# Expert results added up in DRAM: two sums per token by accumulating scatters, each behind the scatter two slots back

## The chip, the cores and the metric

One core of a Trainium2 chip runs the kernel. The metric is the device time of one execution in microseconds (us).

## The reference

An audio tower layer on 8 sequences of 371 tokens (375 input frames, context 5) with 256 features: a convolution as one matrix product with normalisation, causal attention with 16 heads and residual, then a layer norm and a mixture of 16 experts, of which each token uses four, beside one shared expert.

```python
probs = softmax(xf @ gate_w.T)
top_w, top_idx = top_k(probs, 4)
top_w = top_w / sum(top_w)
h1 = einsum('td,ehd->teh', xf, w1); h3 = einsum('td,ehd->teh', xf, w3)
eout = einsum('teh,edh->ted', silu(h1) * h3, w2)
moe_out = einsum('ted,te->td', eout, combine)      # four non-zero weights per token
shared = silu(xf @ sw1.T) * (xf @ sw3.T) @ sw2.T
out = h + moe_out + shared
```

## The kernel before

**Steps.** The sequences go through a pipeline of steps s = -2 to 7: in step s sequence s+2 is convolved and projected, s+1 has its score maxima taken, s is attended to, and s-1 is routed to its experts. SyncE (the queue of nearly all loads and stores) splits Q and K over a scratch in DRAM each step and loads them back (L379 to L388). At the end of a step it stores the normalised token rows (`store_rows`, L394). In step 6 it also loads the expert weights (L368). Step 7 runs beside the first 24 slots of the expert stage.

**Routing.** A token row is 269 numbers wide: 256 features, four expert numbers, four weights, four places (`C_PLACE`) and one number `C_OUTSIDE`. GpSimd sends each row four times by an indirect DMA (`send`, L1444 to L1449) into the region of its expert in `expert_rows`. Rows of padding follow each region: their expert number is -2, and their `C_OUTSIDE` is B*T*TOPK, past the end of the results. Before, the place of a choice is 4*token + choice.

**Slots.** The expert stage works on 132 slots of 128 rows: 24 shared ones and 108 expert ones, in the list `ORDER` (18 shared slots first; six more among the later ones). For slot j SyncE loads 128 rows of `expert_rows` into one of 8 buffers (`load_slot`, L413), TensorE transposes them, makes the hidden units, transposes these and multiplies with w2 (L774, L788, L796, L802), ScalarE and VectorE work in between, and VectorE scales the result by its weight (`scale`, L1340). `places(j)` (L1317 to L1331) finds the weight (`factor`) and the place (`place_i`) of each row. It waits at L1327 until the scatter of eight slots back has landed (`result_sent[u]`).

**Scatter.** GpSimd comes to the expert stage after its last step (L1527). For each expert slot it waits for `y_scaled` and issues one indirect DMA that writes `scaled` (128 rows of 256 f32, 1 KB each) to its places in `results`, a DRAM tensor of four rows per token. Places outside are dropped by a bounds check. At twelve of the slots it also issues a late send (L1538). Scatters don't wait for one another.

**Tail.** SyncE waits for all scatters (L455). Then it loads one tile of 128 tokens after another, four rows each, 4 KB per token (`load`, L458, eight in flight). VectorE adds two and two (`pairs`, L1376), then the two sums (`choices`, L1381). GpSimd adds the residual (L1545), ScalarE's queue stores the tile (L990 to L993).

**Order.** Every engine runs its own program in order, and each wait is on a semaphore against a constant.

Of the kernel before, what the change touches and what calls it, by code (L numbers as in the profile page):

```python
# [25 lines left out]
E, HID, TOPK = 16, 128, 4  # L26
# [9 lines left out]
DEEP = 8  # L36
# [19 lines left out]
EPS = 1e-5  # L56
NEG = -1.0e30
ROUTE_OPS = 13

GATHERED, SUMMED = 8, 6  # L60
VW = 32

F32 = mybir.dt.float32
# [49 lines left out]
def sends_before(j):  # L113

    return sum(i < j and i % DEEP == j % DEEP for i in EXPERT_SLOTS)


def build(nc, xT_d, convw_d, vec_d, cols_d, qkb_d, wqkv_d, wo_d, gate_d, w13_d, w2_d, out_d):
    with ExitStack() as ctx:
        def sb(name, shape, dt=F32):  # L120
            return ctx.enter_context(nc.sbuf_tensor(name, shape, dt))
# [4 lines left out]
        def sem(name):  # L126
            return ctx.enter_context(nc.semaphore(name))
# [3 lines left out]

        expert_rows = nc.dram_tensor("expert_rows", (NE * REGION + 128, ROW), F32, kind="Internal").ap()

        results = nc.dram_tensor("results", (TOPK * (B * T + 128 - ROWS[-1]), D), F32, kind="Internal").ap()


        vec = sb("vec", [128, 6, D])
# [111 lines left out]
        scaled = sb("scaled", [128, DEEP, D])  # L249

        total = sb("total", [128, SUMMED, D])
        yc = sb("yc", [128, GATHERED, TOPK, D])
        pair_sum = sb("pair_sum", [128, 2, 2, D])
# [27 lines left out]
        position_ready, rows_sent, late_sent, pad_const, pad_sent, tail_sent = sem("position_ready"), sem("rows_sent"), sem("late_sent"), sem("pad_const"), sem("pad_sent"), sem("tail_sent")  # L281
# [10 lines left out]
        pair_ready, choice_ready, total_ready = sem("pair_ready"), sem("choice_ready"), sem("total_ready")  # L292
# [58 lines left out]
        def _(sp):  # L351
# [8 lines left out]
            def step(s, p, F, M, X, R):  # L360
                f, m = s + 2, s + 1
                if s == B - 2:
                    sp.wait_ge(v_mm_ready, NT * B)
                    sp.wait_ge(parts_ready, 4 * B)
                    sp.wait_ge(resid_ready, NT * B)
                    for half in range(2):
                        sp.wait_ge(qk_stored[half], 16 * B)
                    for c in range(KC):  # L368
                        sp.dma_start(w13[:, c], w13_d[:, c]).then_inc(w_in, 16)
                for half in range(2):  # L370
                    if M:
                        wait_apart(sp, evac["mt"], 2 * m + half + 1)
                        for i in range(PARTS):
                            sp.dma_start(Qs[1 - p][SROWS + i:SROWS + i + 1, half * HH:(half + 1) * HH, 0:T],
                                         nmT[i * HH:(i + 1) * HH, 0:T]).then_inc(nmax_in[half], 16)
                    if F:
                        wait_apart(sp, parts_ready, 4 * f + 2 * half + 2)
                        wait_apart(sp, stack_in[half], 16 * 12 * f)
                        sp.dma_start(qk_scratch[half].rearrange("q a p t -> p q a t"),  # L379
                                     qkp[:, :, :, half, :]).then_inc(qk_stored[half], 16)  # L380
                        if X:
                            wait_apart(sp, ex_ready, H * s + (half + 1) * HH)
                        wait_apart(sp, qk_stored[half], 16 * (f + 1))
                        for qk, (stack, part) in enumerate(((Qs, Q_PART), (Ks, K_PART))):
                            for c in range(len(part)):
                                sp.dma_start(stack[p][HS * c:HS * (c + 1), half * HH:(half + 1) * HH, 0:T],  # L386
                                             qk_scratch[half, qk, part[c]].rearrange("(h d) t -> d h t", d=HS)
                                             ).then_inc(stack_in[half], 16)  # L388
                if s == 0:
                    sp.dma_start(w2[:], w2_d).then_inc(w_in, 16)  # L390
                if R and s < B - 1:
                    store_rows(s - 1)

# [8 lines left out]
            sp.dma_start(results[TOPK * B * T:], padding[0:TOPK * (128 - ROWS[-1]), 0:D]).then_inc(tail_sent, 16)  # L402
            steps(sp, step)


# [52 lines left out]
            def load(n):  # L458
                b, t = n // NT, n % NT
                i = n % GATHERED  # L460
                sp.dma_start(yc[:, i].rearrange("p k d -> p (k d)"),
                             results[TOPK * (T * b + 128 * t):TOPK * (T * b + 128 * (t + 1))]
                             .rearrange("(p k) d -> p (k d)", k=TOPK)).then_inc(yc_in[i], 16)

            sp.wait_ge(tail_sent, 16)
            for n in range(B * NT):
                if n >= GATHERED:
                    sp.wait_ge(pair_ready, n - GATHERED + 1)
# [528 lines left out]
        def _(dve):  # L997
# [27 lines left out]
                dve.wait_ge(rt_chain, ROUTE_OPS * (s - 1) + k)  # L1025

            def route_logits(s, p):
                nc.vector.tensor_scalar(n2s[1 - p][:, :, C_PLACE:C_PLACE + TOPK], n2s[1 - p][:, :, C_PLACE:C_PLACE + TOPK], float(2 * TOPK * T), None,
                                        ALU.add).then_inc(rt_chain, 1)
                dve.wait_ge(logits_ready, s)  # L1030
                nc.vector.tensor_copy(logit[:].rearrange("p t e -> p (t e)"), route_place(s, "lg", 0)[:, 0:NT * E]).then_inc(evac["lg"], 1)
# [341 lines left out]
            scale(SLOTS - 2)  # L1373
            scale(SLOTS - 1)

            def pairs(n):  # L1376
                r, i = ROWS[n % NT], n % GATHERED
                dve.wait_ge(yc_in[i], 16 * (n // GATHERED + 1))
                nc.vector.tensor_tensor(pair_sum[0:r, n % 2], yc[0:r, i, 0:2], yc[0:r, i, 2:4], ALU.add).then_inc(pair_ready, 1)

            def choices(n):  # L1381
                r = ROWS[n % NT]
                dve.wait_ge(pair_ready, n + 1)
                if n >= SUMMED:
                    dve.wait_ge(total_ready, n - SUMMED + 1)
                nc.vector.tensor_tensor(choice_sum[0:r, n % SUMMED, :], pair_sum[0:r, n % 2, 0], pair_sum[0:r, n % 2, 1],
                                        ALU.add).then_inc(choice_ready, 1)

            for n in range(B * NT):
                if n >= 2:  # L1390
                    dve.wait_ge(choice_ready, n - 1)
                pairs(n)
                if n:
                    choices(n - 1)
            choices(B * NT - 1)


        @block.gpsimd
        def _(pool):
# [21 lines left out]
            nc.gpsimd.memset(padding[:], 0.0).then_inc(pad_const, 1)  # L1421
            pool.wait_ge(pad_const, 1)
            nc.gpsimd.memset(padding[:, C_EXPERT:C_EXPERT + TOPK], -2.0).then_inc(pad_const, 1)
            nc.gpsimd.memset(padding[:, C_OUTSIDE:C_OUTSIDE + 1], float(B * T * TOPK)).then_inc(pad_const, 1)
            nc.gpsimd.memset(n2s[0][:], 0.0).then_inc(pad_const, 1)
            nc.gpsimd.memset(n2s[1][:], 0.0).then_inc(pad_const, 1)
            pool.wait_ge(pad_const, 5)
            for p, n2 in enumerate(n2s):

                nc.gpsimd.iota(n2[:, :, C_PLACE:C_PLACE + TOPK], pattern=[[TOPK * 128, NT], [1, TOPK]], base=TOPK * T * (p - 2),  # L1430
                               channel_multiplier=TOPK, allow_small_or_imprecise_dtypes=True).then_inc(route_init, 1)
            for dst, pattern, per_partition in (
                    (slot_no[:], [[1, LATE]], 0), (slot_offset[:], [[128, LATE]], 0), (tile_start[:], [[128, TILES_OF_ONE]], 0),
                    (region_start[:], [[0, 1]], REGION), (next_row[:], [[REGION, NE]], 0), (up_to[:], [[1, NE]], -1)):
# [146 lines left out]
```

## Time and profile before

| | us |
|---|---|
| median of 3 runs | 750.81 |
| lowest, highest | 749.03, 759.24 |
| the profiled execution's time | 746.69 |
| its span, first to last instruction | 744.9 |

| engine | busy us | share of the span |
|---|---|---|
| TensorE matmul | 601.6 | 81% |
| VectorE | 523.0 | 70% |
| GpSimd | 413.9 | 56% |
| ScalarE | 276.4 | 37% |

The mean granted clock of TensorE is 0.921 of full speed. All DMA traffic is 103.5 MB.

How to read it: a share of busy time is a mean over stages with different limits. The span has three parts here: the steps up to about 500 us, the rest of the expert stage up to 696 us, and the tail of 49 us. Each has to be read by itself.

### The profile page before, as it was taken

How to read it: one execution, taken by the hardware profiler on the slowest of the kernel's cores; microseconds unless marked ns; L12 is line 12 of the kernel's file. 1: busy time of each engine (PE TensorE's matmuls, PEld its weight loads, DVE VectorE, ACT ScalarE, POOL GpSimd, SP SyncE). 2: the span in 40 equal slices, each digit the busy share in tenths (PEclk: the TensorE clock that was granted, in tenths of full speed). 3: DMA queues.
4: the chain of work that ended last, by engine and by line, in shares of the span. 5: the costliest groups of instructions: out<-in, count | busy, mean ns of one | idle time of the engine just before them, and what ended most of it. 6: DMA issues, size and time to landing. Idle time of an engine off the chain costs nothing.

```text
span 744.9 us, 14270 instructions
## 1 busy us (share of the span) xinstructions
PE 601.6 (81%) x4020; PEld 435.9 (59%) x4020; DVE 523.0 (70%) x1847; ACT 276.4 (37%) x596; POOL 413.9 (56%) x643
## 2 busy tenths in 40 slices
PE   3738599899988988999987679999899999999100
PEld 3425265575655755656655357677788888888000
DVE  2417457687777696786876644577877888888595
ACT  0301226355344364363544344434434444443000
POOL 3403144353784783965947445537577555656475
PEclk9858979999989999999999889999999999999655
DMA  4083661764817627539379543335496555552595
GB/s 159 31 128 38 100 96 34 123 164 80 168 52 123 140 80 119 124 92 156 83 112 211 224 141 90 88 90 172 134 294 191 164 161 156 153 164 88 222 411 207
DMA packets 87660, 103.54 MB, mean 139 GB/s; under 512 B 14200, under 2 KB 77639, under 8 KB 87201
## 3 DMA queue, kind: packets, MB, share of 16 engines
q1 hardware_dynamic: 70833, 73.01, 42.1%
q0 software_dynamic: 11840, 24.98, 10.4%
q10 hardware_dynamic: 4912, 4.65, 2.2%
q8 instruction: 35, 0.57, 0.3%
q14 instruction: 40, 0.33, 0.2%
HBM read 59.57 MB, written 44.63 MB: 140 GB/s over the span
## 4 chain that ended last, share of the span: by engine, by line
PE 43%; POOL 20%; DMA 16%; DVE 7%; SPq 5%; issue 5%; ACT 3%; POOLq 0%; DVEq 0%
PE ex L788 12%; PE pv L802 7%; POOL expert_rows L1447 7%; DMA Ks<-qk_scratch 7%; DMA qk_scratch<-qkp 5%; SPq L386 5%; PE work L774 4%; PE work L596 4%; POOL P L1458 3%; PE mx L788 3%; POOL total L1545 2%; PE pv L580 2%; POOL P L1461 2%; PE mx L796 2%; POOL qkp L1486 2%
## 5 line engine op out<-in xcount | busy, mean ns | idle before, releaser
L1531 POOL DMA_INDIRECT results<-scaled,place_i x108 | 105.4, 976 | 65.6 <-issue 50.3
L853 ACT ACTIVATE P<-ex 128x742 f32<-128x742 f32 x128 | 101.0, 789 | 81.6 <-PE ex L568 78.5
L1447 POOL DMA_INDIRECT expert_rows<-n,row_i x96 | 101.5, 1057 | 20.5 <-issue 19.9
L788 PE MATMUL ex<-w,rowsT 128*128 (+1 forms) x432 | 111.5, 381 | 0.9 <-ACT rowsT L964 0.7
L1458 POOL TENSOR_SCALAR_AFFINE_SELECT P<-P 128x256 f32<-128x256 f32 x128 | 52.6, 411 | 82.2 <-ACT P L853 81.3
L1102 DVE TENSOR_REDUCE nmax<-mx 128x1 f32<-128x371 f32 x128 | 68.6, 536 | 38.0 <-PE mx L547 37.8
L802 PE MATMUL pv<-w,hiddenT 128*128 (+1 forms) x264 | 79.5, 383 | 0.2 <-DVE scaled L1340 0.2
L788 PEld LDWEIGHTS ex<-w,rowsT 128*128 128x128 f32 x432 | 73.7, 190 | 7.2 <-issue 1.6
L964 ACT ACTIVATE rowsT<-work 128x256 f32<-128x256 f32 x132 | 50.7, 384 | 63.0 <-PE work L774 62.1
L1301 DVE COPY hiddenT<-mx 128x128 f32<-128x128 f32 x132 | 38.4, 291 | 46.4 <-PE mx L796 46.2
L596 PE MATMUL work<-convw,xT 128*128 128x256 f32 (+1 forms) x240 | 62.0, 411 | 7.3 <-DVE u L1110 7.3
L1480 POOL TENSOR_TENSOR rstd<-mv,neg_half 128x1 f32<-128x1 f32 (+1 forms) x48 | 27.9, 581 | 62.3 <-DVE mv L1176 60.8
L546 PE MATMUL mx<-mask_bf,ident_bf 128*128 128x115 bf16 x128 | 29.0, 226 | 39.5 <-DMA Ks<-qk_scratch 24.9
L596 PEld LDWEIGHTS work<-convw,xT 128*128 128x128 f32 (+1 forms) x240 | 47.6, 207 | 15.5 <-DVE u L1110 7.7
L580 PE MATMUL pv<-P,V 128*32 128x371 f32 (+2 forms) x768 | 49.7, 394 | 4.1 <-POOL P L1461 3.6
L1105 DVE TENSOR_REDUCE nmax<-mx 128x1 f32<-128x256 f32 x128 | 52.9, 414 | 0.0
L774 PE MATMUL work<-ident,rows 128*128 128x128 f32 x264 | 51.2, 276 | 1.5 <-issue 1.5
L1340 DVE TENSOR_SCALAR scaled<-pv,factor 128x256 f32<-128x256 f32 x108 | 52.1, 483 | 0.4 <-PE pv L802 0.2
L974 ACT ACTIVATE silu<-ex 128x128 f32<-128x128 f32 x108 | 30.0, 278 | 52.9 <-PE ex L788 52.9
L546 PEld LDWEIGHTS mx<-mask_bf,ident_bf 128*128 128x128 bf16 x128 | 13.1, 102 | 62.3 <-DMA Ks<-qk_scratch 28.4
L566 PE MATMUL ex<-Qs,Ks 99*128 99x371 bf16 x128 | 43.1, 337 | 4.8 <-ACT P L853 4.1
L802 PEld LDWEIGHTS pv<-w,hiddenT 128*128 128x128 f32 x264 | 40.1, 192 | 10.6 <-issue 1.1
(207 smaller groups left out, 1356.6 us busy)
## 6 DMA issues: line engine op xcount, KB each, us to landing
rows<-expert_rows SPq DMA_DIRECT2D x108, 134.5 KB
yc<-results SPq DMA_DIRECT2D x24, 512.0 KB, 10.6
qk_scratch<-qkp SPq DMA_DIRECT2D x16, 556.5 KB, 5.3
Qs<-qk_scratch SPq DMA_DIRECT2D x96, 92.8 KB, 3.7
Ks<-qk_scratch SPq DMA_DIRECT2D x96, 92.8 KB, 5.4
w<-w_in SPq DMA_DIRECT2D x3, 2176.0 KB
expert_rows<-n SPq DMA_DIRECT2D x24, 128.0 KB
rows<-expert_rows SPq DMA_DIRECT2D x24, 128.0 KB
```

Of the source, the lines that this page charges most:

```text
L580: mm = pe.matmul(pv[32 * j:32 * j + VW, values_bank(s, g), q0:T], V[p][:, kt, h, :], probs, start=(kt == 0), stop=(kt == NT - 1))
L596: mm = pe.matmul(w[0:ROWS[t], 0:D], xT[:, 128 * t + c:128 * t + c + ROWS[t]], convw[:, c, :], start=(c == 0), stop=(c == CONTEXT - 1))
L774: mm = pe.transpose(rowT_place(j)[:, 128 * c:128 * (c + 1)], rows[:, u, 128 * c:128 * (c + 1)], ident[:])
L788: mm = pe.matmul(hid_place(j), rowsT[:, j % 2, 128 * c:128 * (c + 1)], w13[:, c, bass.ds(expert[n], 1), :].rearrange("p a h -> p (a h)") i ...
L802: pe.matmul(y_place(j), hiddenT[:, j % 2, :], w2[:, bass.ds(expert[n], 1), :].rearrange("p a d -> p (a d)") if kind == "expert" else w2[:, ...
L853: nc.scalar.activation(P[:, h % 8, :, :], ex[:, :, 0:T], ACT.Exp).then_inc(exp_done, 1)
L1102: nc.vector.tensor_reduce(nmax[:, 2, h:h + 1], mx[:, 0, 0:T], AX.X, ALU.max, negate=True).then_inc(mxa_done, 1)
L1105: nc.vector.tensor_reduce(nmax[:, 1, h:h + 1], mx[:, 1, 128:384], AX.X, ALU.max, negate=True).then_inc(mxb_done, 1)
L1340: nc.vector.tensor_scalar(scaled[:, j % DEEP, :], y_place(j), factor[:, j % DEEP, 0:1], None, ALU.mult).then_inc(y_scaled, 1)
L1447: nc.gpsimd.indirect_dma_start(out=expert_rows, out_offset=bass.IndirectOffsetOnAxis(ap=row_i[0:ROWS[t], n:n + 1], axis=0), in_=n2[0:ROWS[ ...
L1458: nc.gpsimd.affine_select(out=blocks, in_=blocks, pattern=[[0, 2], [1, 128]], compare_op=ALU.is_ge, fill=0.0, base=0, channel_multiplier=-1)
L1531: nc.gpsimd.indirect_dma_start(out=results, out_offset=bass.IndirectOffsetOnAxis(ap=place_i[:, u:u + 1], axis=0), in_=scaled[:, u, :], in_ ...
```

## The change

Before, each of a token's four results has a row of its own in `results`. Now there are two tensors of one row per token, and each scatter adds its rows to what is there (`compute_op=ALU.add`). Expert slot x goes to tensor x % 2. A place is now the token's number (the iota and L1028 change for that). Padding rows are no longer dropped: they are added to 128 rows behind the last token, one for each partition. As two adding scatters to one tensor must not overlap, scatter x waits until scatter x-2 has landed. Both tensors are set to zero by SyncE in steps 1 to 6, two DMAs of 512 KB a step, and GpSimd waits for these before its first scatter. In the tail a tile takes two loads of 1 KB per token, and one sum on VectorE in place of two; the buffer is free when that sum is done.

```diff
+SUMS = 2
+ZEROS = 6
+SUM_ROWS = 128 * 4 * ZEROS + 128
...
-        results = nc.dram_tensor("results", (TOPK * (B * T + 128 - ROWS[-1]), D), F32, kind="Internal").ap()
+        results = [nc.dram_tensor(f"results{a}", (SUM_ROWS, D), F32, kind="Internal").ap() for a in range(SUMS)]
...
+                if 1 <= s <= ZEROS:
+                    for a in range(SUMS):
+                        sp.dma_start(results[a][512 * (s - 1):512 * s].rearrange("(p k) d -> p k d", k=4),
+                                     padding[:, 0:D].unsqueeze(1).to_broadcast([128, 4, D])).then_inc(zeros_sent, 16)
                 if R and s < B - 1:
                     store_rows(s - 1)
...
-                sp.dma_start(yc[:, i].rearrange("p k d -> p (k d)"),
-                             results[TOPK * (T * b + 128 * t):TOPK * (T * b + 128 * (t + 1))]
-                             .rearrange("(p k) d -> p (k d)", k=TOPK)).then_inc(yc_in[i], 16)
-
-            sp.wait_ge(tail_sent, 16)
+                for a in range(SUMS):
+                    sp.dma_start(yc[:, i, a, :], results[a][T * b + 128 * t:T * b + 128 * (t + 1)]).then_inc(yc_in[i], 16)
...
-                nc.vector.tensor_tensor(pair_sum[0:r, n % 2], yc[0:r, i, 0:2], yc[0:r, i, 2:4], ALU.add).then_inc(pair_ready, 1)
...
-                nc.vector.tensor_tensor(choice_sum[0:r, n % SUMMED, :], pair_sum[0:r, n % 2, 0], pair_sum[0:r, n % 2, 1],
-                                        ALU.add).then_inc(choice_ready, 1)
...
+                nc.vector.tensor_tensor(choice_sum[0:r, n % SUMMED, :], yc[0:r, i, 0], yc[0:r, i, 1], ALU.add).then_inc(choice_ready, 1)
...
-            nc.gpsimd.memset(padding[:, C_OUTSIDE:C_OUTSIDE + 1], float(B * T * TOPK)).then_inc(pad_const, 1)
+            nc.gpsimd.iota(padding[:, C_OUTSIDE:C_OUTSIDE + 1], pattern=[[0, 1]], base=B * T, channel_multiplier=1,
+                           allow_small_or_imprecise_dtypes=True).then_inc(pad_const, 1)
...
+            pool.wait_ge(zeros_sent, 16 * SUMS * ZEROS)
             for j in range(EXPERT_SLOTS[0], SLOTS):
                 u = j % DEEP
                 if ORDER[j][0] == "expert":
+                    x = ORDER[j][1]
+                    if x >= SUMS:
+                        was = EXPERT_SLOTS[x - SUMS]
+                        pool.wait_ge(result_sent[was % DEEP], 16 * (sends_before(was) + 1))
                     pool.wait_ge(y_scaled, j + 1)
                     nc.gpsimd.indirect_dma_start(
-                        out=results, out_offset=bass.IndirectOffsetOnAxis(ap=place_i[:, u:u + 1], axis=0),
-                        in_=scaled[:, u, :], in_offset=None, bounds_check=B * T * TOPK - 1, oob_is_err=False
-                    ).then_inc(result_sent[u], 16)
+                        out=results[x % SUMS], out_offset=bass.IndirectOffsetOnAxis(ap=place_i[:, u:u + 1], axis=0),
+                        in_=scaled[:, u, :], in_offset=None, compute_op=ALU.add).then_inc(result_sent[u], 16)
```

## Rows read from the trace of the kernel before

**Rows 1.** Chain that ended last: start us, us, what it was.

```profile
560.14 0.87 PE ex L788 x4
...
690.40 1.14 PE pv L802 x4
692.50 0.97 POOL results L1531
693.78 2.07 DMA results<-scaled,place_i
```

**Rows 2.** Timeline, expert stage: start us, us, engine line op [idle before <-releaser].

```profile
602.27 0.48 DVE L1340 TENSOR_SCALAR scaled<-pv,factor 128x256 f32<-128x256 f32 x1
...
603.53 0.97 POOL L1531 DMA_INDIRECT results<-scaled,place_i  x1 [0.66 <-issue]
...
603.90 0.48 DVE L1340 TENSOR_SCALAR scaled<-pv,factor 128x256 f32<-128x256 f32 x1
...
605.16 0.97 POOL L1531 DMA_INDIRECT results<-scaled,place_i  x1 [0.65 <-issue]
```

**Rows 3.** Busy time by stretch: expert stage and tail; last PEclk, DMA share, GB/s.

```profile
560.00:692.00 132.00, 131.38 (x723) 110.18 (x721) 110.04 (x476) 52.66 (x159) 81.33 (x83) 1.00 0.50 149
...
705.00:735.00 30.00, 0.00 (x0) 0.00 (x0) 29.35 (x39) 0.00 (x0) 23.24 (x19) 0.50 1.02 403
```

**Rows 4.** Line L1531: all scatters, those from 560 us, landings of 576 to 692.

```profile
L1531 POOL DMA_INDIRECT results<-scaled,place_i x108: 971/972/1138, 508.0 to 693.8; - x108
...
L1531 POOL DMA_INDIRECT results<-scaled,place_i x80: 971/972/991, 561.3 to 693.8; - x80
...
DMA to landing us min/median/max: 2.4/2.6/4.8
```

**Rows 5.** Timeline, tail: SyncE's loads, VectorE's and GpSimd's sums.

```profile
696.04 27.69 SPq L461 DMA_DIRECT2D yc<-results  x24
...
701.48 0.42 DVE L1386 TENSOR_TENSOR choice_sum<-pair_sum 128x256 f32<-128x256 f32 x1
701.98 0.72 POOL L1545 TENSOR_TENSOR total<-choice_sum,resid 128x256 f32<-128x256 f32 x1 [7.23 <-DVE choice_sum L1386]
...
710.02 1.23 POOL L1545 TENSOR_TENSOR total<-choice_sum,resid 115x256 f32<-115x256 f32 x1 [0.36 <-DVE choice_sum L1386]
710.58 0.95 DVE L1386 TENSOR_TENSOR choice_sum<-pair_sum 128x256 f32<-128x256 f32 x1
...
711.61 1.23 POOL L1545 TENSOR_TENSOR total<-choice_sum,resid 128x256 f32<-128x256 f32 x1 [0.36 <-DVE choice_sum L1386]
```

**Rows 6.** DMA queues from 696 to 745 us, ScalarE's: packets, MB, share.

```profile
q10 hardware_dynamic: 3376, 3.04, 18.2%
```

**Rows 7.** Timeline of SyncE's queue, steps 1 and 2.

```profile
198.93 2.71 SPq L398 DMA_DIRECT2D expert_rows<-n  x3
218.05 2.01 SPq L374 DMA_DIRECT2D Qs<-nmT  x3
...
230.75 2.70 SPq L386 DMA_DIRECT2D Qs<-qk_scratch  x6
```

**Rows 8.** Timeline of GpSimd: the first scatter, and a send.

```profile
508.00 1.02 POOL L1531 DMA_INDIRECT results<-scaled,place_i  x1 [0.30 <-issue]
...
536.90 0.96 POOL L1447 DMA_INDIRECT expert_rows<-n,row_i  x1 [0.30 <-issue]
```

**Rows 9.** DMA issues: the smallest load, KB, median us to landing.

```profile
cols<-cols_in SPq DMA_DIRECT2D x1, 2.0 KB, 2.4
```

**Rows 10.** Line L990: landings of the tail's 24 stores.

```profile
DMA to landing us min/median/max: 1.7/5.9/6.6
```

**Rows 11.** Timeline of SyncE and TensorE, end of step 6.

```profile
434.88 1.41 SPq L398 DMA_DIRECT2D expert_rows<-n  x3
...
437.95 3.67 SPq L420 DMA_DIRECT2D rows<-expert_rows  x8
...
440.15 0.41 PE L774 MATMUL work<-ident,rows 128*128 128x128 f32 x2 [1.48 <-issue]
```

More of the change, by code:

```diff
@@ L58 @@
 ROUTE_OPS = 13
+SUMS = 2
+ZEROS = 6
+SUM_ROWS = 128 * 4 * ZEROS + 128
+assert 128 * 4 * ZEROS >= B * T + 128 - ROWS[-1] and SUM_ROWS >= B * T + 128
 GATHERED, SUMMED = 8, 6
@@ L251, in build @@
         total = sb("total", [128, SUMMED, D])
-        yc = sb("yc", [128, GATHERED, TOPK, D])
-        pair_sum = sb("pair_sum", [128, 2, 2, D])
+        yc = sb("yc", [128, GATHERED, SUMS, D])
         choice_sum = sb("choice_sum", [128, SUMMED, D])
@@ L280, in build @@
         rt_chain, chosen_ready, margin_ready, e4_ready = sem("rt_chain"), sem("chosen_ready"), sem("margin_ready"), sem("e4_ready")
-        position_ready, rows_sent, late_sent, pad_const, pad_sent, tail_sent = sem("position_ready"), sem("rows_sent"), sem("late_sent"), sem("pad_const"), sem("pad_sent"), sem("tail_sent")
+        position_ready, rows_sent, late_sent, pad_const, pad_sent, zeros_sent = sem("position_ready"), sem("rows_sent"), sem("late_sent"), sem("pad_const"), sem("pad_sent"), sem("zeros_sent")
         tb_chain, counted, table_ready = sem("tb_chain"), sem("counted"), sem("table_ready")
@@ L291, in build @@
         yc_in = [sem(f"yc_in{i}") for i in range(GATHERED)]
-        pair_ready, choice_ready, total_ready = sem("pair_ready"), sem("choice_ready"), sem("total_ready")
+        choice_ready, total_ready = sem("choice_ready"), sem("total_ready")
         out_sent = [sem(f"out_sent{i}") for i in range(SUMMED)]
@@ L401, in _ @@
             sp.dma_start(expert_rows[NE * REGION:NE * REGION + 128], padding[:]).then_inc(pad_sent, 16)
-            sp.dma_start(results[TOPK * B * T:], padding[0:TOPK * (128 - ROWS[-1]), 0:D]).then_inc(tail_sent, 16)
             steps(sp, step)
@@ L460, in load @@
                 i = n % GATHERED
-                sp.dma_start(yc[:, i].rearrange("p k d -> p (k d)"),
-                             results[TOPK * (T * b + 128 * t):TOPK * (T * b + 128 * (t + 1))]
-                             .rearrange("(p k) d -> p (k d)", k=TOPK)).then_inc(yc_in[i], 16)
-            sp.wait_ge(tail_sent, 16)
+                for a in range(SUMS):
+                    sp.dma_start(yc[:, i, a, :], results[a][T * b + 128 * t:T * b + 128 * (t + 1)]).then_inc(yc_in[i], 16)
             for n in range(B * NT):
                 if n >= GATHERED:
-                    sp.wait_ge(pair_ready, n - GATHERED + 1)
+                    sp.wait_ge(choice_ready, n - GATHERED + 1)
                 load(n)
@@ L1027, in route_logits @@
             def route_logits(s, p):
-                nc.vector.tensor_scalar(n2s[1 - p][:, :, C_PLACE:C_PLACE + TOPK], n2s[1 - p][:, :, C_PLACE:C_PLACE + TOPK], float(2 * TOPK * T), None,
+                nc.vector.tensor_scalar(n2s[1 - p][:, :, C_PLACE:C_PLACE + TOPK], n2s[1 - p][:, :, C_PLACE:C_PLACE + TOPK], float(2 * T), None,
                                         ALU.add).then_inc(rt_chain, 1)
@@ L1374, in _ @@
             scale(SLOTS - 1)
-            def pairs(n):
+            for n in range(B * NT):
                 r, i = ROWS[n % NT], n % GATHERED
-                dve.wait_ge(yc_in[i], 16 * (n // GATHERED + 1))
-                nc.vector.tensor_tensor(pair_sum[0:r, n % 2], yc[0:r, i, 0:2], yc[0:r, i, 2:4], ALU.add).then_inc(pair_ready, 1)
-            def choices(n):
-                r = ROWS[n % NT]
-                dve.wait_ge(pair_ready, n + 1)
+                dve.wait_ge(yc_in[i], 16 * SUMS * (n // GATHERED + 1))
                 if n >= SUMMED:
                     dve.wait_ge(total_ready, n - SUMMED + 1)
-                nc.vector.tensor_tensor(choice_sum[0:r, n % SUMMED, :], pair_sum[0:r, n % 2, 0], pair_sum[0:r, n % 2, 1],
-                                        ALU.add).then_inc(choice_ready, 1)
[L1389 to L1395, printed above, removed]
+                nc.vector.tensor_tensor(choice_sum[0:r, n % SUMMED, :], yc[0:r, i, 0], yc[0:r, i, 1], ALU.add).then_inc(choice_ready, 1)
         @block.gpsimd
@@ L1428, in _ @@
             for p, n2 in enumerate(n2s):
-                nc.gpsimd.iota(n2[:, :, C_PLACE:C_PLACE + TOPK], pattern=[[TOPK * 128, NT], [1, TOPK]], base=TOPK * T * (p - 2),
-                               channel_multiplier=TOPK, allow_small_or_imprecise_dtypes=True).then_inc(route_init, 1)
+                nc.gpsimd.iota(n2[:, :, C_PLACE:C_PLACE + TOPK], pattern=[[128, NT], [0, TOPK]], base=T * (p - 2),
+                               channel_multiplier=1, allow_small_or_imprecise_dtypes=True).then_inc(route_init, 1)
             for dst, pattern, per_partition in (
```

## Prediction

> **What bounds the kernel now.** I read the profile from its end backwards. First the chain of work that ended last, [rows 1]. From 560 us on it is one TensorE matmul group after another up to 691.5, then the last scatters with the landing of the last one, a load of results, and sums of VectorE and GpSimd to the end (the last rows in [rows 5]). So there are two stages to look at: the expert stage, bound by TensorE, and a tail that TensorE has no part in. The other stages are touched only by the zero fill.
>
> Second, the order of time in the expert stage, [rows 2]. `scaled` (L1340) starts at 602.27 and again at 603.90: one slot takes 1.63 us. TensorE is busy 131 of the 132 us from 560 to 692 [rows 3]. GpSimd issues one scatter (L1531) per slot, 0.97 us of its own time, and waits for VectorE's `scaled` in between. That wait is the free room that the change uses.
>
> Third, the scatter line itself, by window, [rows 4]: 108 scatters, 28 before 560.5 and 80 after, landing 2.6 us (median) after their start in the steady part, 2.4 at best there, 4.8 at worst.
>
> Fourth, the tail, [rows 3, 5]. A tile takes 1.59 us (`total` starts at 710.02 and 711.61). VectorE and GpSimd take turns: `choice_sum` takes 0.42 us where nothing runs beside it and 0.95 beside a `total`; `total` takes 0.72 alone and 1.23 beside a VectorE sum. At the same time the 16 DMA engines are full (share 1.02, 403 GB/s). So the tail has two bounds at nearly the same height, and both must come down for it to get shorter.
>
> **What is removed: half of the tail's reads, and one of its two VectorE sums.** Per tile the loads go from 524 KB in rows of 4 KB to 262 KB in rows of 1 KB; the stores stay at about 127 KB (3.04 MB [rows 6] over 24 tiles). By engines a tile costs 0.42 (`choice_sum`) and 0.72 (`total`) taken in turn: 1.14 us. By DMA it moves about 389 KB. The price of 1 KB rows has two neighbours. The tail's own stores are such rows: 3.04 MB in 18.2% of 48.9 us [rows 6], 342 GB/s, so 1.14 us. The expert stage, nearly all 1 KB rows, moves 149 GB/s at a share of 0.50 [rows 3], 298 GB/s at full, so 1.31 us. At the old 403 GB/s it would be 0.97. I take 1.15 us: 24 x (1.59 - 1.15) = 10.6, with the first tile's `pair_sum` about **-11 us**, between -7 (1.31) and -14 (1.0). The 48 loads cost SyncE about 0.45 us each by the nearest burst (six in 2.70 us [rows 7]), 0.9 us per tile, hidden under 1.15. The tail took 744.9 - 696.0 = 48.9 us, so 38 remain.
>
> **What is added: a wait for the scatter two back.** Scatter x may start only when x-2 has landed. Behind the waiting scatter on GpSimd stand the other sum's scatter and, for twelve slots, a send (L1447). Behind those waits VectorE: it writes `factor` of a buffer only when the scatter eight slots back has landed (L1327). So the stall reaches TensorE a few slots later and slows the whole stage. Two chains run side by side, so a pair of scatters takes at least C = (landing time L) + (time from the semaphore to the scatter's start). The point from which it decides is 2 x 1.63 = 3.25 us.
>
> The second term is in [rows 2]: `scaled` ends at 602.27 + 0.48 = 602.75 and the scatter that waits for it starts at 603.53; then 604.38 and 605.16. That is 0.78 us, both times. It isn't the 0.30 between scatters that wait for nothing [rows 8], and far above the 0.08 after which `total` follows `choice_sum` (711.53 to 711.61, [rows 5]). Only SyncE comes closer with a DMA: the last scatter landed at 693.78 + 2.07 = 695.85 and SyncE's load is at 696.04 [rows 1, 5], 0.19 us. I take 0.77. So with an accumulation that cost nothing C would already be 2.6 + 0.77 = 3.37, just over 3.25.
>
> The first term grows, since the destination must be read before it is written. No row shows an accumulating DMA. From below: nothing, L = 2.6. From above: a whole load put in series; the smallest loads of the trace land after 2.4 us [rows 9], L = 5.0. Between them: the smallest load lands 0.7 us later than the quickest store (2.4 against 1.7 [rows 9, 10]), my estimate of what reading DRAM in place of SBUF adds; and 131 KB more at the full rate of 403 GB/s are 0.3 us. I take this, as the reads of a scatter's rows can overlap one another: L = 2.6 + 0.7 + 0.3 = **3.6**, C = **4.37**.
>
> The 2.6 us of [rows 4] are for 131 KB, which at 403 GB/s take 0.3. The Trainium skill puts a GpSimd-issued DMA at a fixed 2 us or so plus its bytes, most of it the wait until the target memory confirms the write (DMA: Bandwidth & Descriptors, "Anatomy of one DMA"). By that rule L would be 2.3 before, and the row is 0.3 above it. It speaks against this change all the same, since by it every link of a chain of scatters pays the fixed part.
>
> **The zero fill.** SyncE writes 12 x 0.5 MB behind the stack loads of steps 1 to 6. In steps 1 to 5 SyncE then has nothing for some 15 us: row stores end at 201.6, the next issue is at 218.05 [rows 7]. About 1 MB at 298 GB/s is 3.5 us, so these are hidden; were that cover gone, it would be up to 3.5 per step. In step 6 they go just ahead of the row stores at 434.88; SyncE waits for these stores (L409) before it loads the first slot at 437.95, and TensorE, in order, takes that slot at 440.15 after idling 1.5 us [rows 11]. The stores now queue behind 1 MB: **+4 us** (3.5, and two issues of 0.4), all else of step 7 stands behind it. Range 0 to 5. The wait for `zeros_sent` at GpSimd comes 65 us later, at no cost. The dropped bounds check and the new iota come to nothing: a scatter with the check takes GpSimd 0.97 us [rows 4], a send without it 0.96 [rows 8], and the iota stands where a memset stood. Padding rows are now written too: 108 x 128 = 13,824 rows for 11,872, 16% more, part of the DMA room (share 0.50).
>
> **The sum.** The first scatter starts at 508.0 [rows 8] + 4 = 512. The last one is 53 pairs later plus one issue: 512 + 53 x 4.37 + 1.3 = 744.9, and lands 3.6 later, 748.5; SyncE 0.2; tail 38: 786.7 us of span. This execution's time is 1.8 above its span (746.69 to 744.9): 788.5, rounded **789**. That execution lies 4 below the median 750.81, which I leave in the range. About 42 us more than before: +49 in the expert stage, +4 before it, -11 in the tail.
>
> **Rivals.**
> *The chain stays hidden* (the other side). One mechanism: GpSimd prepares the scatter before the wait and not behind it, so that the 0.78 us fall away, or the landing shortens, and L plus wake stay under 3.25. Then only +4 and -11 count: 744.9 - 7 + 1.8 = 740. For it: idle DMA engines let the last scatter land in 2.07 [rows 1]. Against: the 2.6 of 72 scatters, and two rows with 0.78. Chance 0.10.
>
> *Only the bytes are added.* L = 2.6 + 0.3, C = 3.67. Until 561 us other work fills the gap (28 scatters in 53 us, 3.8 per pair); then 40 pairs x (3.67 - 3.25) = +17, +4, -11, and 1.8: 757. For it: nothing in the rows forbids that the two reads overlap. Against: a load from DRAM lands 0.7 later than a store in [rows 9, 10]. Chance 0.20. The Trainium skill tells of the adding in the DMA engines as this case: two reads for one write, and the add itself costs no cycles (Collectives: The Full Stack, "The bandwidth ceiling").
>
> *Read and write in series.* L = 5.0, C = 5.77: 512 + 306 + 1.3 + 5.0 + 38.2 + 1.8 = 864. For it: read and write of one row depend on each other, and GpSimd may write more descriptors. Against: eight rows per DMA engine can overlap. Chance 0.10, the half-way cases above 835 with it.
>
> *The forecast* (C from 4.0 to 5.2): chance 0.60.
>
> **How the numbers follow.** Each 0.1 us of C is 5.4 us. The 2% band about 750.81 (what a measurement of this kernel can tell from no change) ends at 766, where C is 3.95. Faster by 2% means 735.8: the chain hidden and the tail at its best, 0.03. Within 2%: the rest of the hidden case and most of the second, 0.25. Slower 0.72. The range leaves 0.1 on each side: 752 to 835. The forecast's own range is 769 to 833.
>
> **What would show it.** Scatters in steady state 4.4 us apart per pair, each released by the landing of the one two back; landing median 3.6; a scatter's start 0.8 after the landing that it waited for; TensorE waiting for `scaled`, its busy share in the stage near 0.75; a tail of 38 us at 1.15 per tile; first scatter near 512. It fails if landing is under 2.5 or over 4.5, or if TensorE, idle a quarter of each slot, is granted less than the 1.00 of [rows 3].

## The result, and the profile after

The changed kernel takes 808.92 us (median of 4 runs, 803.62 to 810.79) against 753.95 beside it: a ratio of 1.072 with a 95% interval of 1.062 to 1.082. It is slower.

The page of the changed kernel, its sections 1 to 3; each digit of section 2 is a fortieth of the span:

```profile
span 806.3 us, 14258 instructions
PE 627.0 (78%) x4020; PEld 439.4 (54%) x4020; DVE 493.5 (61%) x1823; ACT 275.8 (34%) x596; POOL 466.4 (58%) x643
...
PE   3838499998989989899786599888878988888500
...
q0 software_dynamic: 22208, 26.98, 20.3%
```

VectorE lost 30 us of work, GpSimd gained 52. The software queue q0, which carries the scatters and the sends, takes 20.3% of the DMA engines' time where it took 10.4%, for 8% more bytes, and it moves 22,208 packets where it moved 11,840. In the chain of work that ended last GpSimd has 38% and TensorE 17%; before, it was 20% and 43%.

Cutting the span at the first scatter and at the tail's first load shows where the 61.4 us of span came from.

| | first scatter starts | expert stage from there | tail | span |
|---|---|---|---|---|
| before | 508.0 | 188.0 | 48.9 | 744.9 |
| after | 519.4 | 253.8 | 33.0 | 806.3 |
| difference | +11.4 | +65.8 | -15.8 | +61.4 |
| predicted | +4 | +49 | -11 | +42 |

The scatter line, now L1529, answers to [rows 4]. First over the whole span, then the landings from 640 to 745 us:

```profile
L1529 POOL DMA_INDIRECT results<-scaled,place_i x108: 1539/1542/1637, 519.4 to 769.4; - x108
its engine sat idle before it (us, times) until:
  DMA results<-scaled,place_i: 58.6, 77
...
DMA to landing us min/median/max: 3.7/3.9/5.8
```

77 of 108 scatters waited for a landing. The landing, counted from the scatter's start, takes 3.9 us in place of 2.6. And GpSimd's own time for one scatter is 1.54 us in place of 0.97, which the prediction had not priced.

The timeline of the changed kernel from 650 us on, GpSimd's scatters with VectorE's `factor` (L1334) among them, answers to [rows 2]:

```profile
648.96 1.54 POOL L1529 DMA_INDIRECT results<-scaled,place_i  x1 [1.02 <-DMA results<-scaled,place_i]
...
650.80 1.54 POOL L1529 DMA_INDIRECT results<-scaled,place_i  x1 [0.30 <-issue]
...
652.87 0.16 DVE L1334 TENSOR_REDUCE factor<-hits 128x2 f32<-128x8 f32 x1 [1.09 <-DMA results<-scaled,place_i]
653.04 1.54 POOL L1529 DMA_INDIRECT results<-scaled,place_i  x1 [0.69 <-DMA results<-scaled,place_i]
...
657.00 0.16 DVE L1334 TENSOR_REDUCE factor<-hits 128x2 f32<-128x8 f32 x1 [0.27 <-DMA results<-scaled,place_i]
...
657.47 1.54 POOL L1529 DMA_INDIRECT results<-scaled,place_i  x1 [0.30 <-issue]
```

By the trace's semaphore updates the scatter of 648.96 lands at 652.78. VectorE, which is a full eight buffers ahead, is released by the same landing and starts 0.09 us behind it. The next scatter of that chain starts 0.17 us behind VectorE, 0.27 us behind the landing itself. From the scatter at 639.98 to that at 742.47 there are 47 steps, 4.36 us for a pair: a median landing and the 0.27 make 4.2, the slower landings the rest.

In the part before that, the late sends take their turn on GpSimd. The timeline of GpSimd:

```profile
578.05 1.55 POOL L1529 DMA_INDIRECT results<-scaled,place_i  x1 [0.30 <-DVE scaled L1346]
579.91 0.99 POOL L1440 DMA_INDIRECT expert_rows<-n,row_i  x1 [0.30 <-issue]
581.20 1.56 POOL L1529 DMA_INDIRECT results<-scaled,place_i  x1 [0.30 <-issue]
583.06 0.99 POOL L1440 DMA_INDIRECT expert_rows<-n,row_i  x1 [0.31 <-issue]
584.36 1.56 POOL L1529 DMA_INDIRECT results<-scaled,place_i  x1 [0.30 <-issue]
```

No landing is waited for here: the only gaps are the 0.30 us between two of GpSimd's DMAs. GpSimd itself is the bound here, at 3.15 us for a scatter and a send. From 519.4 to 640 a pair of scatters takes 5.13 us on average (47 steps).

The tail of the changed kernel in the same columns as [rows 3]:

```profile
780.00:795.00 15.00, 0.00 (x0) 0.00 (x0) 9.00 (x14) 0.00 (x0) 10.64 (x14) 0.50 1.05 357
```

VectorE is busy 9 of 15 us, where it was busy 29.35 of 30; the DMA engines are still full, at 357 GB/s in place of 403.

### The profile page after: what moved, and what is told of

Its sections match the earlier page's. It is cut to its first block, busy times and chain, and to the rows that moved or that the text cites. A ratio compares the mean times of both kernels' runs of the same rounds, so it can differ in the third digit from the quotient of the medians.

```text
span 806.3 us, 14258 instructions
## 1 busy us (share of the span) xinstructions
PE 627.0 (78%) x4020; PEld 439.4 (54%) x4020; DVE 493.5 (61%) x1823; ACT 275.8 (34%) x596; POOL 466.4 (58%) x643
## 3 DMA queue, kind: packets, MB, share of 16 engines
q0 software_dynamic: 22208, 26.98, 20.3%
## 4 chain that ended last, share of the span: by engine, by line
POOL 38%; PE 17%; DMA 17%; issue 15%; DVE 6%; SPq 5%; ACT 2%; POOLq 0%; DVEq 0%
POOL results L1529 18%; POOL expert_rows L1440 9%; DMA Ks<-qk_scratch 6%; DMA qk_scratch<-qkp 5%; SPq L391 5%; POOL P L1451 3%; PE work L602 3%; DMA results<-scaled,place_i 3%; PE mx L794 2%; POOL P L1454 2%; PE pv L586 2%; POOL qkp L1479 2%; POOL total L1542 2%; PE work L623 2%; DMA gate<-gate_in 1%
## 5 line engine op out<-in xcount | busy, mean ns | idle before, releaser
L1529 POOL DMA_INDIRECT results<-scaled,place_i x108 | 167.2, 1548 | 68.3 <-DMA results<-scaled,place_i 58.6
L794 PE MATMUL ex<-w,rowsT 128*128 (+1 forms) x432 | 115.0, 390 | 4.4 <-ACT rowsT L970 2.1
L808 PE MATMUL pv<-w,hiddenT 128*128 (+1 forms) x264 | 85.2, 405 | 0.2 <-DVE scaled L1346 0.2
L794 PEld LDWEIGHTS ex<-w,rowsT 128*128 128x128 f32 x432 | 75.6, 195 | 12.8 <-issue 6.7
L1334 DVE TENSOR_REDUCE factor<-hits 128x2 f32<-128x8 f32 x108 | 17.4, 161 | 86.1 <-DMA results<-scaled,place_i 84.6
L602 PE MATMUL work<-convw,xT 128*128 128x256 f32 (+1 forms) x240 | 61.4, 407 | 8.7 <-DVE u L1116 8.7
L802 PE MATMUL mx<-ident,hidden 128*128 128x128 f32 x132 | 39.9, 302 | 28.3 <-DVE hidden L1313 27.4
```

Source lines behind the costliest of these rows:

```text
L602: mm = pe.matmul(w[0:ROWS[t], 0:D], xT[:, 128 * t + c:128 * t + c + ROWS[t]], convw[:, c, :], start=(c == 0), stop=(c == CONTEXT - 1))
L794: mm = pe.matmul(hid_place(j), rowsT[:, j % 2, 128 * c:128 * (c + 1)], w13[:, c, bass.ds(expert[n], 1), :].rearrange("p a h -> p (a h)") i ...
L808: pe.matmul(y_place(j), hiddenT[:, j % 2, :], w2[:, bass.ds(expert[n], 1), :].rearrange("p a d -> p (a d)") if kind == "expert" else w2[:, ...
L1529: nc.gpsimd.indirect_dma_start(out=results[x % SUMS], out_offset=bass.IndirectOffsetOnAxis(ap=place_i[:, u:u + 1], axis=0), in_=scaled[:, ...
```

## The experiments

**Plain writes in the changed kernel.** One edit:

```diff
-                        in_=scaled[:, u, :], in_offset=None, compute_op=ALU.add).then_inc(result_sent[u], 16)
+                        in_=scaled[:, u, :], in_offset=None).then_inc(result_sent[u], 16)
```

> The changed kernel with plain writes in place of additions: the wait for the scatter two back, the zero fill, the unchecked padding rows and the short tail all stay (the sums are wrong, since a later result overwrites an earlier one). If the addition itself is what costs, GpSimd's time per scatter falls from 1.54 back to 0.97 us, the landing from 3.9 to 2.6, and a pair takes 2.6 + 0.4 to 0.8 = 3.0 to 3.4 us: the stage is bound by TensorE again, 188 to 192 us from the first scatter to the last landing, and the time is 809 - 64 = 743 to 750 us. If the dropped bounds check or the 16% more rows made the scatter slow, 1.5 us and about 800 us stay.

Measured: 751.53 us, ratio 0.998 (0.993 to 1.003). The scatter line of this kernel and its queue q0, then a link of its chain that ended last and the scatter that it released:

```profile
L1529 POOL DMA_INDIRECT results<-scaled,place_i x108: 954/962/1006, 520.3 to 717.3; - x108
...
q0 software_dynamic: 11840, 26.98, 10.8%
```

```profile
641.65 4.00 DMA results<-scaled,place_i
...
645.92 0.96 POOL L1529 DMA_INDIRECT results<-scaled,place_i  x1 [1.49 <-DMA results<-scaled,place_i]
```

GpSimd's time is back at 0.96 us, so the 0.58 us come with the addition. The dropped check and the padding rows don't cause them, as both are still here. The stage takes 199.5 us (520.34 to 719.85), between the 188 of before and the 254 of after. So the addition accounts for about 54 of the 66 us, the wait with a plain landing for about 12. The profiled execution took 756.64 us, 5 above the median, so the 12 may be somewhat too much. The time equals that of before because the short tail pays for the rest.

The addition also costs the DMA engines. For the same 26.98 MB queue q0 moves 11,840 packets here and 22,208 with the addition, 96 more per scatter, and its share of the engines' time goes from 10.8% to 20.3% of the span. Worked out per scatter, that is 0.76 us more of all 16 engines. In the trace a plain scatter's rows go in 32 packets of 4 KB, those of an adding one in 128 packets of 1 KB, one for each row.

The landing isn't back at 2.6 us. The trace has it whole for only 25 of this kernel's 108 scatters, with 3.3 us as the median from 560 to 700 us. If each scatter's last semaphore update is taken as its landing, the median from 600 to 690 us is 3.1 us here, 2.6 in the kernel before and 4.0 in the changed one. So about 0.5 us of the longer landing are here without any addition. A scatter starts 0.27 us behind the landing that it waits for (641.65 + 4.00 to 645.92), as in the changed kernel.

**Four chains instead of two.** This separates the wait from GpSimd's own time.

```diff
+CHAINS = 4
...
-                    if x >= SUMS:
-                        was = EXPERT_SLOTS[x - SUMS]
+                    if x >= CHAINS:
+                        was = EXPERT_SLOTS[x - CHAINS]
...
-                        out=results[x % SUMS], ...
+                        out=results[x % CHAINS], ...
```

> The changed kernel with four DRAM tensors for the scatters in turn, each scatter behind the one four back; zero fill and tail as before cover only two of them (the output leaves out the other half of the results). If the wait for the landing is all that slows the stage, the wait is gone (3.9 us of landing within four slots, 6.5 us) and the stage falls from 254 to 188 us: 809 - 66 = 743 us. If GpSimd's own time is a bound beside it, 108 x (1.54 + 0.30) + 12 x 1.28 = 214 us stay: 809 - 40 = 769 us, with GpSimd idle only 0.30 us between scatters.

Measured: 771.80 us, ratio 1.031 (1.025 to 1.037). The scatter line of this kernel, and two steps of its timeline:

```profile
L1530 POOL DMA_INDIRECT results<-scaled,place_i x108: 1539/1543/1637, 514.4 to 729.1; - x108
...
655.17 1.54 POOL L1530 DMA_INDIRECT results<-scaled,place_i  x1 [0.31 <-issue]
657.02 1.54 POOL L1530 DMA_INDIRECT results<-scaled,place_i  x1 [0.30 <-issue]
```

GpSimd no longer waits for any landing, and still a scatter takes 1.85 us, more than a slot's 1.63. The stage takes 218.6 us (514.4 to 733.0), against the 214 of the expectation. So there are two causes, one behind the other. GpSimd's longer instruction lifts the stage from 188 to about 219 without any wait, and the wait for the landing lifts it to 254. Taking the wait away does not bring the stage back.

**Half the columns.** Is GpSimd's longer time a price of bytes? The results, the zero fill and the tail's loads are halved with the scatters.

```diff
-                        in_=scaled[:, u, :], in_offset=None, compute_op=ALU.add)...
+                        in_=scaled[:, u, 0:D // 2], in_offset=None, compute_op=ALU.add)...
```

> The changed kernel with every accumulating scatter cut to the first 128 of 256 columns (512 bytes a row instead of 1 KB; zero fill and tail loads halved with it; the other half of the columns is left out). If GpSimd's 1.54 us are a price per row, they stay and only the landing gets shorter, by up to 0.3 us: a pair goes from 4.3 to about 4.0 in the steady part, and the time to some 785 to 795. If they go with the bytes, the scatter takes 1.25 us, and the time falls to about 765.

Measured once: 773.93 us. The scatter line, its landings from 600 to 700 us, and queue q0:

```profile
L1530 POOL DMA_INDIRECT results<-scaled,place_i x108: 1537/1544/1638, 511.7 to 736.8; - x108
...
DMA to landing us min/median/max: 3.2/3.3/4.3
...
q0 software_dynamic: 22208, 19.90, 15.6%
```

The 1.54 us stay at half the bytes, and so does the number of packets: neither goes with the size. Whether they go with the 128 rows wasn't tried, as every scatter has 128. The landing falls by 0.6 us, twice as much as expected. At 3.3 us the median link (3.6 us with the start) no longer binds, as GpSimd needs 3.7 us for two scatters. The later landings still do: the stage takes 228.5 us in this one profile, against 218.6 with four chains.

**The wait alone, in the kernel before.**

```diff
+                    x = ORDER[j][1]
+                    if x >= 2:
+                        was = EXPERT_SLOTS[x - 2]
+                        pool.wait_ge(result_sent[was % DEEP], 16 * (sends_before(was) + 1))
                     pool.wait_ge(y_scaled, j + 1)
```

> The kernel before with one edit: each plain scatter waits for the landing of the one two back. If a scatter starts 0.78 us after what it waits for (the prediction's reading), a pair takes 2.6 + 0.78 = 3.38 us against 3.25: +5 us, 755. If it starts about 0.35 us after the landing, as in the changed kernel, a pair takes 2.95 and nothing moves: 750. If the landing of a plain scatter under the wait is 3.3 us, as in plain_chain, and that doesn't come from the padding rows: 3.65 a pair in the worst places, +5 to +10.

Measured: 772.07 us, ratio 1.033 (1.028 to 1.039), far more than any of the three. The timeline of this kernel, and three links of its chain that ended last:

```profile
643.98 0.16 DVE L1328 TENSOR_REDUCE factor<-hits 128x2 f32<-128x8 f32 x1 [0.74 <-DMA results<-scaled,place_i]
...
644.65 0.97 POOL L1535 DMA_INDIRECT results<-scaled,place_i  x1 [1.11 <-DMA results<-scaled,place_i]
```

```profile
635.70 4.83 DMA results<-scaled,place_i
641.29 2.60 DMA results<-scaled,place_i
...
656.28 4.06 DMA results<-scaled,place_i
```

The link that starts at 641.29 lands at 643.89. VectorE starts 0.09 us behind that and GpSimd's scatter 0.76 us, the prediction's 0.77. From 644.65 to 654.84 three pairs take 3.40 us each, as its 2.6 + 0.77 has it. That explains some 6 us over the last 40 pairs. The rest are the late landings: the chain has links of 4.83 and 4.06 us beside those of 2.6. A pair that needs 3.4 us where two slots take 3.25 has nothing to catch up with, so a late landing isn't made up for. Pricing the wait with the median of [rows 4] was wrong in kind: its 4.8 us maximum counts too.

**The bounds check given back to the plain chain.** Why does the wait cost 22 us of stage in the kernel before (210.3 us from 508.7 to 719.0, against 188), but only 12 in the changed kernel with plain writes?

```diff
-                        in_=scaled[:, u, :], in_offset=None).then_inc(result_sent[u], 16)
+                        in_=scaled[:, u, :], in_offset=None, bounds_check=B * T - 1, oob_is_err=False).then_inc(result_sent[u], 16)
```

> plain_chain (the changed kernel with plain writes) with the bounds check of the kernel before given back, so that padding rows are dropped again. In plain_chain a scatter started 0.17 us after VectorE's factor that the same landing released; in before_wait, with the check, 0.67 after it. If the check is what costs these 0.5 us behind a wait, a pair takes 2.6 + 0.77 = 3.4 us, more than the slots' 3.25, and the time goes from 751 up to 760 to 768 us. If the padding rows are what costs (landing 3.3 against 2.6 us), dropping them makes it faster: 745 us.

Measured: 762.41 us, ratio 1.017 (1.012 to 1.022), against 0.998 (0.993 to 1.003) without the check. A line of this kernel, and two links of its chain that ended last with what lies between them:

```profile
L1529 POOLq MOVE  x108: 29/29/29, 517.2 to 731.5; - x108
```

```profile
648.20 2.59 DMA results<-scaled,place_i
...
650.81 0.03 POOLq L1529
650.84 0.50 issue
651.34 0.02 POOLq L1528
651.36 0.19 issue
651.55 2.65 DMA results<-scaled,place_i
```

From the landing (648.20 + 2.59) to the next scatter of the chain it is 0.76 us again, as in before_wait. There is a MOVE on GpSimd's queue for each scatter, as in the kernel before, and 0.50 us behind it. The scatter without a check has neither and starts 0.27 us behind the landing. That the MOVE is what takes the time is likely from its place, but was not tried by itself. Between scatters that don't wait both forms are 0.30 us apart, which is why it doesn't show there.

But the 0.5 us come back in the landing. By each scatter's last semaphore update (600 to 690 us) the checked form lands 2.6 us after its start, the unchecked one 3.1. From one landing to the next of a chain both need 3.35 us in the median (600 to 700 us), and before_wait needs 3.34. The padding rows can't make that difference in the median: they are 1,952 of 13,824 rows and stand together at the ends of the 16 regions, so most scatters write 128 rows in both kernels.

So the check makes this kernel slower by 1.9%, but its 0.5 us at the start don't explain this. What differs between the two profiles is the mean: from 600 to 700 us a pair takes 3.76 us with the check and 3.55 without, and the stage 210.6 us against 199.5. Both are single executions, and this one took 771.63 us, 9 above the median. Why the mean is higher with the check stays open.

**The zero fill alone, in the kernel before**, into two tensors that nobody reads, with GpSimd's wait for it.

```diff
+                if 1 <= s <= 6:
+                    for a in range(2):
+                        sp.dma_start(spare[a][512 * (s - 1):512 * s]..., padding[:, 0:D]...).then_inc(zeros_sent, 16)
```

> The kernel before with the zero fill alone: 12 DMAs of 512 KB in steps 1 to 6 into two tensors that nobody reads, and GpSimd's wait for them. By the prediction's step: +4 us, first scatter near 512 instead of 508. If all of the 11.4 us by which the first scatter came later (519.4) were the fill: +11 us. If it is hidden: 0, and the 11.4 us are the difference of two executions.

Measured: ratio 1.0092 (1.0057 to 1.0126), which is 6.9 us (4.3 to 9.4) of 750.14. SyncE's queue at the end of step 6, which answers to [rows 11]:

```profile
438.35 1.26 SPq L395 DMA_DIRECT2D spare<-padding  x2
439.65 2.83 SPq L404 DMA_DIRECT2D expert_rows<-n  x3
446.25 3.97 SPq L426 DMA_DIRECT2D rows<-expert_rows  x8
```

From the moment when SyncE is through with its DMAs for Qs (here 438.35, before 434.88) to the first load of expert rows it is 7.9 us where it was 3.1. These 4.8 us are the predicted place and about the predicted 4. Over all profiles that stretch is 3.0 to 5.2 us in the five without a fill, and 6.4 to 8.1 in the five with the whole fill here. But SyncE came to this point 3.5 us late already. Part of that can be one execution's difference, part the fill of the earlier steps. In those five profiles without a fill the first scatter starts between 506.6 and 510.5; in those with the fill at 514.4 (four_chains), 517.9 (here), 519.4 (the changed kernel), 520.3 and 523.8 (the two plain chains).

**The fill moved** to steps 0 to 5 and behind the row stores.

```diff
-                if 1 <= s <= ZEROS:
+                if 0 <= s < ZEROS:      # and below store_rows(s - 1)
```

> The changed kernel with the zero fill in steps 0 to 5 and behind the row stores instead of ahead of them. If the fill costs because the row stores of step 6 queue behind it, the first expert rows are loaded about 4 us earlier and the time is 803 to 805 us; if it costs through contention in all steps, nothing changes (809); if it costs 11 us in step 6 alone, 798 us.

Measured: 799.15 us, ratio 1.067 (1.061 to 1.072), against 1.072 (1.062 to 1.082) for the changed kernel. The medians, taken at different times, differ by 10 us, the ratios by 0.5%, and the intervals overlap: inconclusive. Its profile has the first load 3.5 us behind the stores (441.02 to 444.49), as without a fill, and the first scatter at 515.3, so something of the delay stays that isn't step 6's.

**The short tail alone, in the kernel before.** It reads half of the results.

```diff
-                sp.dma_start(yc[:, i].rearrange("p k d -> p (k d)"), results[...4 rows per token...])
+                for a in range(2):
+                    sp.dma_start(yc[:, i, a, :], results[...1 row per token...])
```

> The kernel before with the changed kernel's tail alone: two loads of 128 KB a tile and one sum on VectorE (it leaves out half of the results). By the prediction the tail goes from 48.9 to 38 us: 740. If the 33 us of the changed kernel are the tail's own: -16, 734.

Measured: 735.04 us, ratio 0.986 (0.980 to 0.992). The tail takes 35.1 us in its profile (695.1 to 730.2), 33.0 in the changed kernel. So the tail's gain is real and its own: 14 us by the profiles, 11 (6 to 15) by the ratio. The 2 us more of the changed kernel lie at its very end: from the last `total` to the end of the span it is 7.1 us here, as in the kernel before, and 4.9 in the changed one.

**Fewer bytes in the tail in another way.** The results are kept as bf16, on the kernel before.

```diff
-        results = nc.dram_tensor("results", (...), F32, kind="Internal").ap()
+        results = nc.dram_tensor("results", (...), BF16, kind="Internal").ap()
...
-        scaled = sb("scaled", [128, DEEP, D])
+        scaled = sb("scaled", [128, DEEP, D], BF16)
```

> The kernel before (plain scatters to four places, no wait, no zero fill) with the expert results kept as bf16 in DRAM, which halves the tail's reads in another way. It rounds each expert's result to bf16. If the tail is bound by its bytes together with the sums of VectorE and GpSimd: reads 262 KB a tile, but two VectorE sums stay: 1.59 falls to 1.2 to 1.4 us a tile, 741 to 746. If the bytes alone bind it: 0.97 us a tile, 735. The expert stage stays with TensorE.

Measured: 747.63 us, ratio 0.998 (0.994 to 1.002): nothing. The tail of this kernel, the window, then its timeline:

```profile
710.00:725.00 15.00, 0.00 (x0) 0.00 (x0) 14.69 (x20) 0.00 (x0) 11.75 (x10) 0.50 0.86 249
```

```profile
711.25 0.69 DVE L1380 TENSOR_TENSOR pair_sum<-yc 128x512 f32<-128x512 bf16 x1
711.29 1.23 POOL L1547 TENSOR_TENSOR total<-choice_sum,resid 115x256 f32<-115x256 f32 x1 [0.36 <-DVE choice_sum L1387]
711.86 0.95 DVE L1387 TENSOR_TENSOR choice_sum<-pair_sum 128x256 f32<-128x256 f32 x1
712.84 0.69 DVE L1380 TENSOR_TENSOR pair_sum<-yc 115x512 f32<-115x512 bf16 x1
712.88 1.23 POOL L1547 TENSOR_TENSOR total<-choice_sum,resid 128x256 f32<-128x256 f32 x1 [0.36 <-DVE choice_sum L1387]
```

With 249 GB/s where it was 403, a tile still takes 1.59 us. VectorE and GpSimd taking turns set the pace by themselves. So halving the bytes alone gains nothing, and the change's tail needed the dropped `pair_sum`. The dropped sum alone, with all the bytes, wasn't tried: the DMA engines were full there too [rows 3].

**A version that follows from this.** No accumulating scatter, no wait, no fill. The tail's four rows per token are bf16, and TensorE, idle in the tail, adds them in PSUM.

```diff
...
+                for k in range(TOPK):
+                    mm = pe.matmul(sum_place(n)[0:r], ident_bf[0:r, 0:r], yc[0:r, i, k, :], start=(k == 0), stop=(k == TOPK - 1))
+                mm.then_inc(sum_ready, 1)
...
+                nc.vector.tensor_tensor(total[0:r, n % SUMMED, :], sum_place(n)[0:r], resid[0:r, n, :], ALU.add).then_inc(total_ready, 1)
```

> bf16_results with the tail's sums moved: TensorE, idle there, adds a tile's four results in PSUM by four matmuls with the identity, VectorE adds the residual, GpSimd does nothing. No accumulating scatter, no wait, no zero fill. bf16_results stayed at 1.59 us a tile with fewer bytes, so VectorE and GpSimd taking turns bound it. If that was the last bound, a tile falls to 0.9 to 1.1 us (389 KB at up to 403 GB/s; one VectorE sum of 0.42; four matmuls at 1.2 GHz), and the tail from 48 to about 35 us: 735 us. If four matmuls cost more than 0.4 us each: 1.6 us a tile and nothing gained, 748.

Measured: 732.56 us, ratio 0.976 (0.971 to 0.981): 2.4% faster than the kernel before. Its tail:

```profile
704.00:718.00 14.00, 10.00 (x57) 5.74 (x55) 5.37 (x13) 0.00 (x0) 0.00 (x0) 0.84 1.06 390
```

The tail takes 29.6 us (696.7 to 726.3). VectorE is busy 5.4 of 14 us, GpSimd not at all, and the DMA engines are full at 390 GB/s: now the bytes are the bound.

## Why the prediction was right, and where its steps missed

Forecast were slower, 789 us, with a range of 752 to 835. Measured were 808.92. The main mechanism held: two chains of waits for landings, spread back to TensorE through the eight buffers. The size was 20 us short in the span, from steps that partly cancelled.

- **C = 4.37 us.** In the steady part 4.36, but by other terms, and that the two agree is luck. The forecast added a landing of 3.6 and 0.77 to the start. Measured are 3.9 and 0.27, 4.2 together, and the late landings make the rest.
- **The landing, L = 3.6.** Mis-sized: 3.9, and built otherwise. The sum put all of the growth down to reading DRAM and to the bytes, and left "GpSimd may write more descriptors" to a rival. Of the 1.3 us about 0.5 are in plain_chain already, without any addition. With the addition a scatter's first packet starts 0.3 us later (2.12 us behind the scatter's start against 1.83 in plain_chain, medians), and from the first packet to the last it takes 1.29 us in place of 0.57, with four times the packets. How the reads and the number of packets share in this isn't shown. The 2.6 us that the sum started from stood on 9 landings that the trace has whole, not on 72, but all 56 scatters from 600 to 690 us have the same median.
- **The second term, 0.77 us**, was read rightly for the kernel before (before_wait has 0.76) but carried over wrongly: in the changed kernel it is 0.27 us. The step that failed is "The dropped bounds check and the new iota come to nothing". It compared GpSimd's instruction times, 0.97 and 0.96. Behind a wait the form without a check starts 0.5 us sooner and, as a plain write, lands 0.5 us later, and the plain chain with the check is 1.9% slower. Whether a check would slow the adding chain too was not run.
- **The stage, +49 us.** Measured +66. The sum took one C for all pairs. From 519.4 to 640, pairs take 5.13 us, since twelve sends share GpSimd with scatters of 1.85 us each, and late landings (up to 7.2 us) aren't made up for. That GpSimd's own time becomes a bound, without any wait, stood in no rival; four_chains shows it as 31 us of stage.
- **The zero fill, +4 us, range 0 to 5.** The place was right. Measured alone 6.9 us (4.3 to 9.4), and 11.4 in the one profiled execution of the changed kernel. What lies beyond step 6 isn't settled.
- **The tail, -11 us.** Measured -15.8. The tile time was sized well: 23 steps from the first `total` to the last take 35.8 us before and 25.0 after, -10.8. Left out were the ends. From the first load to the first `total` it is 5.9 us before [rows 5] and 3.1 after, and the short tail alone shows this too. From the last `total` to the end it is 7.1 and 4.9 us, and these 2.2 us the short tail alone doesn't show. The reading that both bounds were at one height was not quite right: bf16_results holds 1.59 us a tile with the DMA engines no longer full.
- **"The chain stays hidden"** fell. **"Only the bytes are added"** fell too, with C = 3.67. The Trainium skill's statement beside it, made for a ReduceScatter, is that the add costs no cycles but needs two reads for one write (Collectives: The Full Stack, "The bandwidth ceiling"). The rows here can't tell the add from the reads: for the same 26.98 MB the packets take twice the engines' time with the addition. half_width prices the bytes at 0.6 us of landing for 64 KB less, which is two to four times a full-rate transfer of them (0.16 us at 403 GB/s for one way).
- The fixed part that the Trainium skill gives a GpSimd-issued DMA, some 2 us (DMA: Bandwidth & Descriptors, "Anatomy of one DMA"), makes 2.3 us with the bytes, as the prediction worked out. The quickest landings in before_wait from 600 to 700 us agree with 2.3, their median is 2.6, and each link of the chain paid it.
- TensorE's busy share from 600 to 740 is 0.87 rather than 0.75, at a granted clock of 0.98: no clock fall behind the loss.

## What to carry to other kernels

A wait for a DMA's landing in a steady loop costs its late landings, not only its median: price it with the spread, and leave slack to catch up. When a DMA changes its form (an addition, a bounds check dropped), look at the issuing engine's own instruction, at the landing, at the start behind a wait, and at the number of packets. Add up start and landing before judging, as what one gains the other may lose. And before halving a stage's bytes, find which of two bounds at nearly one height really holds it: halving the bytes here gave nothing until the adds were moved to an idle engine.

## What the runs showed of the hardware that was not expected

- An indirect scatter of 128 rows takes GpSimd 0.96 us as a plain write and 1.54 us with addition, at 1 KB and at 512 bytes a row alike.
- Such a scatter moves its 1 KB rows in 32 packets of 4 KB as a plain write, and in 128 packets of one row each with addition. Queue q0 took 10.8% of the DMA engines' time with plain writes and 20.3% with additions, for the same bytes.
- An indirect scatter with a bounds check starts 0.76 us behind the landing that it waited for, one without it 0.27 us. Plain writes of 1 KB rows then land after 2.6 and 3.1 us (medians, 600 to 690 us), so that from landing to landing both need 3.35 us. Back to back, both start 0.30 us after the end of the one ahead.
- An accumulating scatter of 128 rows of 1 KB lands 3.6 to 7.2 us after its start, with a median of 3.9.
